# Attention cores written out step by step, value products in two halves, causal zeroing on GpSimd

## What was changed

All 16 steps are written out on all engines, with constants as semaphore targets and offsets. The value products of a key tile come in two halves of its columns, after the second and after the fourth head's scores; the first tile's block and blocks of 128 columns stay whole. In the causal core the mask product on the column scores goes, and GpSimd sets the future part of the exponentials' diagonal blocks to zero (four heads x 128 queries, once per key tile) before the value products read them. The mask product on the row scores stays.

```diff
-        def run(eng, body, ch=None):
...
-            with eng.Fori(0, B - 1) as b:
...
-                for u in range(1, NG + 1):
-                    go(b, u)
...
+        def run(body):
+            for n in range(last_n + 1):
+                body(*[Step(n + d) if 0 <= n + d <= last_n else None for d in (-1, 0, 1, 2, 3)])
...
-                if mask == "causal":
-                    mm = nc.tensor.matmul(out[:, q0:q0 + P], c.causal[:, :], c.identb[:, :], start=False, stop=True)
-                elif mask == "sparse":
+                if mask == "sparse":
...
-            def values(x, kt):
+            def values(x, kt, half):
 
                 q0 = kt * P if tri else 0
...
+                width = T - q0
+                if kt == 0 or width <= P:
+                    parts = [(q0, T), None]
+                else:
+                    parts = [(q0, q0 + width // 2), (q0 + width // 2, T)]
+                if parts[half] is None:
+                    return
+                lo, hi = parts[half]
+                if half == 0:
+                    if kt == 0:
+                        pe.wait_ge(s["vs"], x.n + 1)
+
+                        wait(pe, s["of"], x.n)
+                    pe.wait_ge(s["msk"] if mask == "causal" else s["ex"], 4 * x.n + kt + 1 if mask == "causal" else 16 * x.n + 4 * kt + 4)
                 for j in range(GH):
...
+                    mm = nc.tensor.matmul(s.ps[32 * j:32 * j + 32, 7, lo:hi],
                                           vs[x.par][:, (kt * GH + j) * 32:(kt * GH + j + 1) * 32],
...
+                                          pt[kt % 2][:, j * T + lo:j * T + hi], start=kt == 0,
+                                          stop=kt == TPB - 1 and hi == T)
+                if hi == T:
+                    mm.then_inc(s["ov"], 1)
...
-                        if j == 1:
+                        if j % 2 == 1:
                             if kt:
-                                values(x, kt - 1)
+                                values(x, kt - 1, j // 2)
                             elif before is not None:
-                                values(before, TPB - 1)
+                                values(before, TPB - 1, j // 2)
...
+            def hide_future(x, kt):
+
+                pool.wait_ge(s["ex"], 16 * x.n + 4 * kt + 4)
+                block = copy_rows(pt[kt % 2], T)[:, :, kt * P:(kt + 1) * P]
+                nc.gpsimd.affine_select(out=block, in_=block, compare_op=ALU.is_ge, fill=0.0, base=0,
+                                        pattern=[[0, GH], [1, P]], channel_multiplier=-1).then_inc(s["msk"], 1)
 
             def body(before, x, after, after2, after3):
-                if after is not None:
-                    spread(after)
-            run(pool, body)
+                for kt in range(TPB):
+                    if mask == "causal":
+                        hide_future(x, kt)
+                    if kt == 0 and after is not None:
+                        spread(after)
+            run(body)
```

More of the change, by code:

```diff
@@ L566, in attention_core @@
     sems = ["ld0", "ld1", "ld2", "ld3", "zero", "sel", "ks", "sc", "mx", "nmd", "mt", "mc", "rp", "vs", "st", "ex",
-            "ov", "of", "ot", "norm", "dve", "pool"]
+            "ov", "of", "ot", "norm", "dve", "pool", "msk"]
     bufs = [("qs", NG * GH * T, BF16), ("ks_", NG * GH * T, BF16), ("pt", 2 * GH * T, F32), ("selb", GH, BF16),
@@ L584, in attention_core, with __init__ @@
         class Step:
-            def __init__(self, b, u):
-                self.n, self.b, self.g, self.par = b * NG + u, b + u // NG, u % NG, u % 2
-        def run(eng, body, ch=None):
[L593 to L600, removed]
-            with eng.Fori(0, B - 1) as b:
-                if ch:
-                    ch.start(b)
-                for u in range(1, NG + 1):
-                    go(b, u)
[L606 to L611, removed]
+            def __init__(self, n):
+                self.n, self.b, self.g, self.par = n, n // NG, n % NG, n % 2
+        def run(body):
+            for n in range(last_n + 1):
+                body(*[Step(n + d) if 0 <= n + d <= last_n else None for d in (-1, 0, 1, 2, 3)])
         def wait(eng, sem, value):
-            if not isinstance(value, int) or value > 0:
+            if value > 0:
                 eng.wait_ge(sem, value)
@@ L627, in load @@
                         src = scratch[:, m, q, x.g * GH * D:(x.g + 1) * GH * D]
-                        src = src[x.b] if isinstance(x.b, int) else src[ds(x.b, 1)].rearrange("o r n -> (o r) n")
+                        src = src[x.b]
                         sp.dma_start(copy_rows(dst[x.g][D * slot:D * slot + D, :], T),
@@ L632, in _ @@
             for u in range(3):
-                load(Step(0, u))
+                load(Step(u))
             def body(before, x, after, after2, after3):
@@ L639, in body @@
                     load(after3)
-            run(sp, body)
+            run(body)
         @s.block.tensor
@@ L669, in columns @@
                 mm = nc.tensor.matmul(out[:, q0:T], ks[x.g][:, j * T + kt * P:j * T + (kt + 1) * P],
-                                      qs[x.g][:, j * T + q0:(j + 1) * T], start=True, stop=mask is None)
-                if mask == "causal":
-                    mm = nc.tensor.matmul(out[:, q0:q0 + P], c.causal[:, :], c.identb[:, :], start=False, stop=True)
-                elif mask == "sparse":
+                                      qs[x.g][:, j * T + q0:(j + 1) * T], start=True, stop=mask != "sparse")
+                if mask == "sparse":
                     mm = nc.tensor.matmul(out[:, q0:T], c.identb[:, :],
@@ L678, in columns @@
                 mm.then_inc(s["st"], 1)
-            def values(x, kt):
+            def values(x, kt, half):
                 q0 = kt * P if tri else 0
[L683 to L687, removed]
+                width = T - q0
[11 more added lines that the diff above has]
+                    pe.wait_ge(s["msk"] if mask == "causal" else s["ex"], 4 * x.n + kt + 1 if mask == "causal" else 16 * x.n + 4 * kt + 4)
                 for j in range(GH):
-                    mm = nc.tensor.matmul(s.ps[32 * j:32 * j + 32, 7, q0:T],
+                    mm = nc.tensor.matmul(s.ps[32 * j:32 * j + 32, 7, lo:hi],
                                           vs[x.par][:, (kt * GH + j) * 32:(kt * GH + j + 1) * 32],
-                                          pt[kt % 2][:, j * T + q0:(j + 1) * T], start=kt == 0, stop=kt == TPB - 1)
-                mm.then_inc(s["ov"], 1)
+                                          pt[kt % 2][:, j * T + lo:j * T + hi], start=kt == 0,
+                                          stop=kt == TPB - 1 and hi == T)
+                if hi == T:
+                    mm.then_inc(s["ov"], 1)
             def maxima_to_rows(x):
@@ L719, in _ @@
                     for j in range(GH):
-                        rows(Step(0, u), t, j)
+                        rows(Step(u), t, j)
                     if u and t == 0:
-                        maxima_to_rows(Step(0, 0))
+                        maxima_to_rows(Step(0))
             def body(before, x, after, after2, after3):
@@ L742, in body @@
                         back_to_tokens(before, x.n + 2 if after is not None else x.n + 1)
-            run(pe, body)
-            end = Step(B - 1, NG - 1)
-            values(end, TPB - 1)
+            run(body)
+            end = Step(last_n)
+            values(end, TPB - 1, 0)
+            values(end, TPB - 1, 1)
             back_to_tokens(end, B * NG)
@@ L749, in _ @@
         def _(dve):
-            ch = Chain(dve, s["dve"], per_pass=2 * NG)
+            ch = Chain(dve, s["dve"])
             def maxima(x, t, pair):
@@ L791, in _ @@
                     for pair in range(2):
-                        maxima(Step(0, u), t, pair)
-                split(Step(0, u))
+                        maxima(Step(u), t, pair)
+                split(Step(u))
                 if u == 0:
-                    spread_rows(Step(0, 0))
+                    spread_rows(Step(0))
             def body(before, x, after, after2, after3):
@@ L807, in body @@
                     split(after2)
-            run(dve, body, ch)
-            normalise(Step(B - 1, NG - 1))
+            run(body)
+            normalise(Step(last_n))
         @s.block.scalar
@@ L830, in sums_out @@
                 nc.scalar.copy(s["osb"][:, :], s.ps[:, 7, :]).then_inc(s["of"], 1)
-            rows_out(Step(0, 0))
+            rows_out(Step(0))
             def body(before, x, after, after2, after3):
@@ L846, in body @@
                             rows_out(after)
-            run(act, body)
-            sums_out(Step(B - 1, NG - 1))
+            run(body)
+            sums_out(Step(last_n))
         @s.block.gpsimd
@@ L873, in spread @@
                 ).then_inc(s["vs"], 1)
-            spread(Step(0, 0))
-            def body(before, x, after, after2, after3):
-                if after is not None:
-                    spread(after)
-            run(pool, body)
```

(7 more changed lines are left out.)

## The program it belongs to

```python
# first:  top-64 past keys per query; second: no mask
scores = jnp.einsum('bhqd,bhkd->bhqk', q, k) / np.sqrt(HD)
# third:
causal = jnp.triu(jnp.ones((s, s), dtype=bool), 1)
scores = jnp.where(causal[None, None], -jnp.inf, scores)
attn_w = jax.nn.softmax(scores, axis=-1)
attn = jnp.einsum('bhqk,bhkd->bhqd', attn_w, v)
```

## Where the time went without the edit

| what | before |
| --- | --- |
| median of 3 runs | 2536.72 us |
| profiled execution / its span | 2537.3 / 2535.4 us |
| TensorE busy, share of the span | 1925.8 us, 76% |
| VectorE | 1511.1 us, 60% |
| ScalarE | 909.6 us, 36% |
| GpSimd | 141.6 us, 6% |
| granted TensorE clock, mean | 0.873 |
| second core (879 to 1086 us): TensorE busy, clock | 199.97 us, 1.00 |
| third core (2001 to 2178 us): TensorE busy, clock | 166.30 us, 0.99 |

### Profiler output for the unedited kernel

The page is one execution under the profiler, slowest core; times in us unless marked ns, Lnnn a source line. Parts: engine busy times, 40 slices in busy tenths (PEclk is TensorE's granted clock), DMA queues, the critical chain, the costliest instruction groups (busy, mean ns, idle before and its releaser), DMA issues. The chain is left out here.

```text
span 2535.4 us, 28973 instructions
## 1 busy us (share of the span) xinstructions
PE 1925.8 (76%) x9188; PEld 1080.7 (43%) x9188; DVE 1511.1 (60%) x2430; ACT 909.6 (36%) x1657; POOL 141.6 (6%) x206
## 2 busy tenths in 40 slices
PE   8666999582076699935998878848838699899794
PEld 7433554331063223223445655535624355544363
DVE  4366664535735588646885237268865577479604
ACT  1223556236512377722211222421113467532320
POOL 2000000100000000030000000000000000200101
PEclk9888999796587699977998888979978799999897
DMA  5114220000001422001000010000012322000000
GB/s 174 50 67 58 58 60 25 1 0 0 0 14 66 95 63 62 26 1 67 0 0 0 0 50 1 0 0 0 1 59 75 97 68 60 1 1 0 1 0 34
DMA packets 87087, 84.60 MB, mean 33 GB/s; under 512 B 11973, under 2 KB 82131, under 8 KB 86740
## 3 DMA queue, kind: packets, MB, share of 16 engines
q1 hardware_dynamic: 86996, 83.46, 11.5%
HBM read 62.44 MB, written 20.97 MB: 33 GB/s over the span
## 5 line engine op out<-in xcount | busy, mean ns | idle before, releaser
L756 DVE TENSOR_REDUCE a1a_nmf<-a1a_ps 128x2 f32<-128x1024 f32 x128 | 152.2, 1221 | 34.8 <-PE a1a_ps L650 32.3
L1577 PE MATMUL m_r_ps<-m_wq,m_r_xfb 128*128 128x512 f32 x384 | 170.2, 605 | 3.0 <-DVE m_r_prod L1648 3.0
L841 ACT ACTIVATE a1a_pt<-a1a_ps 128x512 f32<-128x512 f32 x256 | 139.6, 599 | 57.4 <-PE a1a_ps L669 56.5
L756 DVE TENSOR_REDUCE a0a_nmf<-a0a_ps 128x2 f32<-128x256 f32 (+3 forms) x128 | 104.9, 824 | 82.7 <-PE a0a_ps L656 65.3
L841 ACT ACTIVATE a0a_pt<-a0a_ps 128x512 f32<-128x512 f32 (+3 forms) x256 | 110.0, 438 | 86.7 <-PE a0a_ps L674 58.6
L1359 PE MATMUL f0d_ps<-f_down,f0d_ob 128*128 128x256 f32 x192 | 44.4, 396 | 123.0 <-DVE f0d_ob L1329 123.0
L756 DVE TENSOR_REDUCE a3a_nmf<-a3a_ps 128x2 f32<-128x256 f32 (+3 forms) x128 | 102.4, 822 | 57.0 <-PE a3a_ps L653 56.0
L841 ACT ACTIVATE a3a_pt<-a3a_ps 128x512 f32<-128x512 f32 (+3 forms) x256 | 106.2, 437 | 58.2 <-PE a3a_ps L672 52.4
L650 PE MATMUL a1a_ps<-a1a_ks_,a1a_qs 96*128 96x512 bf16 x256 | 102.0, 412 | 19.7 <-DMA a1a_ks_<-a_scratch 14.2
L2392 PE MATMUL i_s_ps<-i_s_xfb,i_wx 128*128 128x512 f32 x256 | 115.1, 592 | 0.0
L1577 PEld LDWEIGHTS m_r_ps<-m_wq,m_r_xfb 128*128 128x128 f32 x384 | 73.8, 194 | 96.2 <-issue 89.5
(11 more groups left out here) (554 smaller groups left out, 4239.7 us busy)
## 6 DMA issues: line engine op xcount, KB each, us to landing
a0a_qs<-a_scratch SPq DMA_DIRECT2D x96, 64.0 KB, 2.8
a0a_ks_<-a_scratch SPq DMA_DIRECT2D x96, 64.0 KB, 2.8
a1a_qs<-a_scratch SPq DMA_DIRECT2D x96, 64.0 KB, 2.4
a1a_ks_<-a_scratch SPq DMA_DIRECT2D x96, 64.0 KB, 2.4
a3a_qs<-a_scratch SPq DMA_DIRECT2D x96, 64.0 KB, 2.6
a3a_ks_<-a_scratch SPq DMA_DIRECT2D x96, 64.0 KB, 2.7
tok_x1b<-in_xT SPq DMA_DIRECT2D x2, 2048.0 KB, 9.4
m_wq<-in_m_wqkv SPq DMA_DIRECT2D x1, 3072.0 KB
```

The costliest lines, as they stand in the source:

```text
L756: nc.vector.tensor_reduce(nm[x.par][:, GH * t + 2 * pair:GH * t + 2 * pair + 2], s.ps[:, 2 * pair:2 * pair + 2, 0:W], AX.X, ALU.max, negat ...
L841: nc.scalar.activation(pt[kt % 2][:, j * T + q0:(j + 1) * T], s.ps[:, 4 + j % 2, q0:T], ACT.Exp).then_inc(s["ex"], 1)
L1577: mm = nc.tensor.matmul(s.ps[:, 2 + 2 * q + u, :], s["xfb"][:, i * T + j * P:i * T + (j + 1) * P], wq[:, i * 3 * EH + q * EH + u * T:i * 3 ...
```

## Measured

The edit hardly moved the run time (+0.24%).

The changed kernel takes 2542.26 us against 2536.89 us before (medians of 20 runs each on the same chips): ratio 1.0024, 95% interval 1.0016 to 1.0032, so 5.4 us slower. The profiled execution spans 2538.1 us.

The account below looks back on a forecast made before the run. TensorE was taken as the limit in all three attention cores. Unrolling -13, halves +28, spread load -10, mask products -14 and GpSimd zeroing +22 summed to +13 us, so 2550 us, range 2525 to 2568.

Parts of the forecast that it names:

- the sign: Whole kernel: slower by 13 us, at 2550 us; chances slower 0.55, same 0.25, faster 0.2.
- writing out: All three attention cores: unrolling some 12 looped head groups per core saves 0.2 to 0.4 us each, about 13 us less.
- the wait for GpSimd: Causal core: a 0.99 us selection plus handover ends 0.7 us too late, 64 times: 45 us, 22 us counted as lost.
- the halves: Value products, all three cores: two blocks split per group in masked cores, three in the second; 28 us more on TensorE.
- The premise: All three attention cores: TensorE is the limit, so any added column or wait in its queue lengthens the step.
- 10 us were to come back: Attention cores: the halves spread TensorE's load and ScalarE starves less, giving back 10 us.
- Dropping the mask product: Causal core, column scores: 256 mask products of 128 columns, about 0.055 us of TensorE each, go; 14 us less.
- The rival that the prediction named: Faster, about 2522 us, if the causal core's selection takes some 0.6 us and halves fill TensorE's gaps; chance of faster 0.2.

## Review

### Why the prediction was wrong

The prediction was 2550 us, 13 us slower, and the change came out 5.4 us slower: the sign was right, the size more than twice too large. The sign is partly luck, as large errors stood against each other: writing out was put 11 us too good, the wait for GpSimd 12 us and the halves 9 us too dear.

The main cause of the slowdown is that the value products are torn apart. They use the array in the shape 128*32, most products around them 128*128 or 96*128, and each visit to the other shape costs TensorE about 0.1 us on the way in and 0.13 us more until the next product starts. In the first core, where TensorE is never idle (164.62 of 164.62 us), two visits more per step made the step 13.75 us in place of 13.21; with both halves issued back to back it was 13.22, and with the late part cut to 16 columns still 13.78. With the steps written out and no zeroing on GpSimd, the halves made the first core as a whole 7.3 us longer, the second 2.0 us and the third nothing. Without the halves, the rest of the change took 2532.35 us. The Trainium skill, page "TensorEngine Tiling (Array Packing)", section "Key Properties", says that changing the tiling mode drains TensorE; the trace agrees: a block in 128*32 begins 0.10 us later behind a product in the full shape than a product of that shape would.

Term by term, by the lengths of the cores:

- Writing the steps out was put at 13 us less, from 10.61 us in the written-out part against 11.00 "in the loop". This step failed in its mechanism. The 10.61 us was the last distance between two steps, which is short because it reaches into a step that has no row products of a later step to make; steps inside the loop took 11.11 us, and fully written-out code has steps of 13.21, 12.79 and 11.00 us and a short last one as well (10.50 in the third core). With the writing out alone the three cores together were 2.1 us shorter and the kernel took 2531.94 us, 1 to 11 us less than before by its interval (ratio 0.9956 to 0.9995).
- The halves were put at 28 us more for TensorE, 0.25 us for each of 112 extra blocks: 8, 12 and 8 us in the three cores, because TensorE was held to be the limit in each. They cost 7.3, 2.0 and 0.0 us. The price was right where TensorE has no slack (0.54 us for two in the first core), but not its reason: it was laid mainly to a fixed time of the block "however narrow", with 0.05 us for switching that no measurement stood behind, and two blocks in a row pay it once. The premise failed in the third core: TensorE had been idle for 4.8 us in ten steps there. The halves cut this idle time from 0.38 to 0.03 us a step (both written out, mask product kept), and the step stayed at 11.00 us.
- Of the 28 us, 10 us were to come back because the spread load starves ScalarE less. 19 us came back, and only a part by spreading. In the third core the visits fell into waits; 0.35 us of about 0.5 us a step is seen as idle time that went, the rest was not followed. In the second core one of three late halves pays no visit, because the products behind it have the same shape, and a gap of 0.28 us a step is gone (977.83 to 978.33 in the kernel that is only written out, where products else follow after 0.22 us). Spreading shows at the end of that core: from GpSimd's last copy of values it took 23.4 us, against 25.9 with whole blocks or with both halves back to back. It shows too against a late part of 16 columns, with which the three cores were 6.0 us longer than with halves.
- Dropping the mask product was put at 14 us less. With the halves and no zeroing at all the third core's step fell from 11.00 to 10.39 us and the core by 9.5 us.
- The wait for GpSimd was put at 22 us, from a selection of 0.99 us. It took 0.64 us, and the wait cost 0.54 us a step (10.93 against 10.39), 9.7 us. The mechanism was right, the size was not. The wait cancels the mask product's removal: the swap of the mask product for the zeroing is worth 0.07 us a step, and over the third core nothing (194.0 against 193.8 us). The rival that the prediction named, faster at 2522 us if the selection took 0.6 us, had the selection right and failed twice: the wait did not nearly hide, so that even with whole blocks the kernel took 2532.35 us, and the halves do not pay for themselves.

By the runs: 2.1 us less for writing out, 9.2 us more for the halves, 9.5 us less for the mask product, 9.7 us more for the wait. That is +7.3 us, against 5.4 us measured and 6.5 us in the three cores of the trace.

### What to carry to other kernels

Count the changes of the array's shape, not the matmuls: blocks in a 32-column shape should be visited rarely and worked off in one go, and breaking one up is free only where TensorE would have waited anyway. Before a written-out remainder is taken as the speed of unrolled code, check that it does the same work as a step in the loop. Moving work from a full engine to an idle one gains only what the new handover leaves: here the 0.61 us a step that the mask product's removal freed came back as a wait of 0.54 us, and the core was no shorter.

### What the runs showed of the hardware

- A change between the array shapes 128*128 and 128*32 costs TensorE 0.10 us before the first product of the new shape, for f32 and for bf16 products (0.26 us behind a product of 384 columns in place of 0.16, 0.15 us behind one of 128 in place of 0.06); f32 products in the full shape begin without it (0.16 us).
- Splitting one block of value products into two that follow each other directly costs TensorE nothing: 0.79 us at 2 x 192 columns (374.38 to 375.17) against 0.78 us at 384 (376.04 to 376.82 in the kernel before).
- A loop whose addresses and semaphore targets come from its counter runs a step as fast as written-out code where TensorE has no slack: 13.21 us in both. Where TensorE waits, a step was 0.05 us (12.84 against 12.79) and 0.11 us (11.11 against 11.00) longer in the loop. Its edge cost 0.4 us in the second core and 0.1 us in the third.
- An in-place selection on four strided pieces of 128 f32 elements took GpSimd 0.64 us, less than the 0.99 us of one on 512 bf16 elements in a row.
